# Five- and seven-slot row rings, a 24-tile ring for pair results, a reordered setup and a folded output weight

### What does this kernel compute?

```python
logits = gelu(xf @ router_w1 + router_b1) @ router_w2 + router_b2
topk_p, topk_i = top_k(softmax(logits), 2)           # 2 of 8 experts, weights renormalised
v = 0; integrated = xf
for _ in range(2):
    ctx = concat([integrated, v])
    x_sh, v_sh = inl(gelu(ctx @ shared_w1) @ shared_w2, integrated, v, mu)
    x_r, v_r = sum over the 2 experts of flat_w * inl(gelu(ctx @ w1[e]) @ w2[e], ...)
    # inl: v' = sigmoid(a)*v - softplus(b)*(x - mu);  x' = x + 0.1*sigmoid(g)*v'
    integrated, v = both mixed by sw = sigmoid(shared_weight) and by halt
refined = gelu(integrated @ refine_w1 + refine_b1) @ refine_w2 + refine_b2
out = xf + integration_weight * refined              # then a layer norm
```

### Which lines change?

- The row ring of the first expert-order stage has 5 slots (`B_RING`), that of the second 7 (`D_RING`, four of them in `vs`, which is free then). SP loads 5 quads ahead; POOL gathers 5 quads ahead (`AHEAD`), so that gather q+5 needs the slot of quad q-2.
- The ring of pair results in the refine stage has 24 tiles instead of 8 (16 of them in `vs`). One semaphore a group (`pairs_moved`) replaces one a slot.
- Setup: x of group 0 and the small weights are loaded first; router_w2, halt_w2 and three biases count to `early_in`. POOL's and PE's wait for `late_in` are gone, DVE's first one is for `early_in`. ACT copies w2 at g = 1; DVE splits w2 at g = 2, the biases at g = 3, the refine weights at g = 4. POOL fills the ones.
- The refine weight rf2 and bias are multiplied by 0.5 * integration_weight once. POOL adds bias and residual in `residual(g)`, ahead of time; `take` adds the product to that. In a round `combine2(g+2)` stands ahead of `take(g)`.

```diff
-        CBS, CB2S = 6, 8
+        CBS, CB2S = 6, 24
+        B_RING, D_RING = 5, 7
...
         def xg_it1(q):
-            at = (q % 3) * 2064
+            at = (q % B_RING) * NT * XW
             return xg_flat[:, at:at + NT * XW].rearrange("p (t n) -> p t n", t=NT)
 
         def xg_it2(q):
-            at = (q % 3) * 2064
-            return xg_flat[:, at:at + NT * 2 * D].rearrange("p (t n) -> p t n", t=NT)
+            i = q % D_RING
+            flat, at = (xg_flat, i * NT * 2 * D) if i < 3 else (vs_flat, (i - 3) * NT * 2 * D)
+            return flat[:, at:at + NT * 2 * D].rearrange("p (t n) -> p t n", t=NT)
 
         def cb1(t):
             return view(xg_flat, (t % CBS) * CBW, 2, 2 * D)
 
         def cb2(t):
-            return view(xg_flat, 2048 + (t % CB2S) * 2 * D, 2, D)
+            i = t % CB2S
+            return view(xg_flat, 2048 + i * 2 * D, 2, D) if i < 8 else view(vs_flat, (i - 8) * 2 * D, 2, D)
...
-        EARLY = 1 + 4 + 1 + 2 + 1 + 1 + 1 + 2 + 2 + 1
-        LATE = 1 + 1 + 2 + 2 + 1 + 1 + 2 + 2
+        EARLY = 1 + 2 + 1 + 4 + 1 + 1 + 1 + 2 + 1 + 2 + 2 + 1 + 2
+        LATE = 2 + 2 + 2 + 1 + 1
...
+            load(xs[:, 0:NT, 0:D], x_dram[0], x_full[0])
             load(mu[:], w["mu"].partition_broadcast(P), early_in)
-            load(xs[:, 0:NT, 0:D], x_dram[0], x_full[0])
+            load(wrh[:, :, 0:HID], w["router_w1"].rearrange("(c p) n -> p c n", p=P), early_in)
+            load(wrh[:, :, HID:P], w["halt_w1"].rearrange("(c p) n -> p c n", p=P), early_in)
+            load(w1_32[:, :, E * HID:], w["shared_w1"].rearrange("(c p) h -> p c h", p=P), early_in)
...
+            load(b1_32, w["expert_b1"].rearrange("e h -> (e h)").unsqueeze(0), early_in)
+            load(b2rh[:, 0:E], w["router_b2"].partition_broadcast(P), early_in)
+            load(b2rh[:, E:E + 1], w["halt_b2"].partition_broadcast(P), early_in)
...
+            sync.wait_ge(consts, 1)
+            load(w2rh[0:HID, 0:E], w["router_w2"], early_in)
+            with nc.allow_non_contiguous_dma(reason="a column"):
+                load(w2rh[HID:P, E:E + 1], w["halt_w2"], early_in)
             for g in range(1, GROUPS):
                 load(xs[:, g * NT:(g + 1) * NT, 0:D], x_dram[g], x_full[g])
...
+            load(b2_32[0:E], w["expert_b2"], late_in)
+            load(b2_32[E:E + 1], w["shared_b2"].unsqueeze(0), late_in)
+            load(rf2_32, w["refine_w2"].rearrange("(c p) n -> p c n", p=P), late_in)
+            load(iw_32, w["integration_weight"].partition_broadcast(P), late_in)
...
             def load_sorted(q):
-                if q == 1:
+                if q == 2:
                     sync.wait_ge(ctrl_filled[1], uses(W_B) // 2)
-                if q >= 3:
-                    sync.wait_ge(ew_done, W_B + q - 3 + 1)
-                load(xg_it1(q), quad_rows(xs_dram, q), xg_full[q % 3])
+                if q >= B_RING:
+                    sync.wait_ge(ew_done, W_B + q - B_RING + 1)
+                load(xg_it1(q), quad_rows(xs_dram, q), xg_full[q % B_RING])
 
             def store_results(n, dram, q, width):
                 sync.wait_ge(ew_done, n + 1)
                 sync.dma_start(quad_rows(dram, q), rb[:, n % 2, :, 0:width]).then_inc(rs_stored[n % 2], 16)
 
             for g in range(GROUPS):
-                sync.wait_ge(scattered[g], 16 * 2 * NT)
-            for q in range(3):
+                sync.wait_ge(pairs_moved[g], 16 * 2 * NT)
+            for q in range(B_RING):
                 load_sorted(q)
             for q in range(QUADS):
                 store_results(W_B + q, rs1_dram, q, 2 * D)
-                if q + 3 < QUADS:
-                    load_sorted(q + 3)
+                if q + B_RING < QUADS:
+                    load_sorted(q + B_RING)
...
+            g_.memset(hl_all[HID:P].rearrange("p (g a) n -> p g a n", a=2)[:, :, 1, :], 1.0).then_inc(const_step, 1)
...
 
             g_.tensor_scalar(w1_32[:, KC:, :], w1_32[:, KC:, :], 20.0, None, ALU.mult).then_inc(w1_scaled, 1)
-            pool.wait_ge(late_in, 16 * LATE)
             center(1)
...
             def gather_state(q):
-                if q >= 3:
-                    pool.wait_ge(ew_done, W_D + q - 3 + 1)
+                if q == 3:
+                    pool.wait_ge(ew_done, W_D)
+                if q >= D_RING:
+                    pool.wait_ge(ew_done, W_D + q - D_RING + 1)
                 for t in range(NT):
                     g_.indirect_dma_start(xg_it2(q)[:, t, :], None, xv_dram,
                                           IndirectOffsetOnAxis(ids[:, q * NT + t:q * NT + t + 1], 0)
-                                          ).then_inc(gx_full[q % 3], 16)
+                                          ).then_inc(gx_full[q % D_RING], 16)
 
             for g in range(GROUPS):
                 pool.wait_ge(xv_stored[g], 32)
             pool.wait_ge(comb_done, TILES)
-            for q in range(3):
+            AHEAD = D_RING - 2
+            for q in range(AHEAD):
                 gather_state(q)
             for q in range(QUADS):
                 products(W_D + q, xg_it2(q)[:, :, 0:D])
-                if q + 3 < QUADS:
-                    gather_state(q + 3)
+                if q + AHEAD < QUADS:
+                    gather_state(q + AHEAD)
...
-                                          ).then_inc(cb2_full[t % CB2S], 16)
...
+            def residual(g):
+                pool.wait_ge(x1_full[g % 2], 16 * (g // 2 + 1))
+                g_.tensor_tensor(x1b[g % 2], x1b[g % 2], rf_b2.unsqueeze(1).to_broadcast([P, NT, D]),
+                                 ALU.add).then_inc(x1b_ready, 1)
 
             pool.wait_ge(ew_done, EWS)
             for i in range(2):
                 pool.wait_ge(rs_stored[i], 16 * stores_before(EWS, i))
-            for t in range(CB2S):
+            for t in range(2 * NT):
                 gather2(t)
-            pool.wait_ge(rf_in, 16 * 3)
+            pool.wait_ge(bias2_scaled, 1)
+            residual(0)
             for g in range(GROUPS):
-                for t in range(CB2S + g * NT, min(CB2S + (g + 1) * NT, TILES)):
-                    gather2(t)
-                pool.wait_ge(refined_taken, g + 1)
-                g_.tensor_tensor(res, res, iw.unsqueeze(1).to_broadcast([P, NT, D]),
-                                 ALU.mult).then_inc(refine_step, 1)
-                pool.wait_ge(refine_step, g + 1)
-                pool.wait_ge(x1_full[g % 2], 16 * (g // 2 + 1))
-                g_.tensor_tensor(res, res, x1b[g % 2], ALU.add).then_inc(res_ready, 1)
+                if g + 2 < GROUPS:
+                    for t in range((g + 2) * NT, (g + 3) * NT):
+                        gather2(t)
+                if g + 1 < GROUPS:
+                    residual(g + 1)
...
-                if g == 0:
+                if g == 1:
                     act.wait_ge(late_in, 16 * LATE)
                     s.copy(w2_top[:, 0:E * CTRL].rearrange("p (e n) -> p e n", n=CTRL), w2_32)
                     s.copy(w2_top[:, E * CTRL:], w2s_32).then_inc(w2_high, 1)
...
-            dve.wait_ge(late_in, 16 * LATE)
+            dve.wait_ge(early_in, 16 * EARLY)
...
-                if g == 0:
+                if g == 2:
                     dve.wait_ge(late_in, 16 * LATE)
                     dve.wait_ge(w2_high, 1)
...
-                    for gg in range(GROUPS):
-                        last = v.memset(hl_all[HID:P, 2 * gg + 1, :], 1.0)
-                    last.then_inc(dve_step, 1)
-                    then()
-
+
+                if g == 3:
                     v.tensor_copy(b2_split[:, 0, :], b2_32).then_inc(dve_step, 1)
...
+                if g == 4:
                     rf1_out = rf_split.rearrange("p (a c n) -> p a c n", a=2, c=KC)
                     rf2_out = rf_split2.rearrange("p (a c n) -> p a c n", a=2, c=RC)
+                    v.scalar_tensor_tensor(rf2_32, rf2_32, 0.5, iw_32.unsqueeze(1).to_broadcast([P, RC, D]),
+                                           ALU.mult, ALU.mult).then_inc(dve_step, 1)
+                    then()
...
             def combine2(g):
+                dve.wait_ge(pairs_moved[g], 2 * 16 * 2 * NT)
                 for t in range(g * NT, (g + 1) * NT):
-                    dve.wait_ge(cb2_full[t % CB2S], 32 * (t // CB2S + 1))
...
             def take(g):
                 u = uses(EWS) + g
                 dve.wait_ge(ctrl_filled[u % 2], u // 2 + 1)
+                dve.wait_ge(x1b_ready, g + 1)
                 if g:
                     dve.wait_ge(final_ready, g)
-                v.tensor_tensor(res, slot_ps(u).rearrange("p (t d) -> p t d", d=D),
-                                rf_b2.unsqueeze(1).to_broadcast([P, NT, D]), ALU.add).then_inc(ctrl_freed[u % 2], 1)
+                v.tensor_tensor(res, slot_ps(u).rearrange("p (t d) -> p t d", d=D), x1b[g % 2],
+                                ALU.add).then_inc(ctrl_freed[u % 2], 1)
+
+            def spread_of(g):
+                u = uses(EWS) + g
                 dve.wait_ge(ctrl_freed[u % 2], u // 2 + 1)
```

(13 more changed lines are left out.)

38 lines of the change are left out of this document (13 added, 25 removed).

### Where does the old version spend its time?

The page is one execution under the profiler, slowest core; times in us unless marked ns, Lnnn a source line. Parts: engine busy times, 40 slices in busy tenths (PEclk is TensorE's granted clock), DMA queues, the critical chain, the costliest instruction groups (busy, mean ns, idle before and its releaser), DMA issues.

```text
span 1938.2 us, 21725 instructions
## 1 busy us (share of the span) xinstructions
PE 1109.8 (57%) x6930; PEld 680.5 (35%) x6930; DVE 1021.0 (53%) x1930; ACT 870.4 (45%) x1339; POOL 718.1 (37%) x699
## 2 busy tenths in 40 slices
PE   5778878888882175224454435553655555525555
PEld 3344445445541032013233213332544444413333
DVE  1755655666642435654444447886343433346664
ACT  2054444545461234536566525444654655523333
POOL 5022231233232301743323355535244344346541
PEclk9588998989896566657667767766877777767778
DMA  4935643663406800222333354321122232232321
GB/s 90 142 68 84 105 85 54 105 108 68 56 24 181 241 23 14 99 96 73 125 99 106 113 189 159 130 87 55 44 84 80 66 92 72 66 114 82 90 79 44
DMA packets 151613, 178.72 MB, mean 92 GB/s; under 512 B 33192, under 2 KB 127683, under 8 KB 151374
## 3 DMA queue, kind: packets, MB, share of 16 engines
q1 hardware_dynamic: 134480, 124.71, 28.4%
q0 software_dynamic: 17024, 52.58, 8.8%
HBM read 100.12 MB, written 76.87 MB: 91 GB/s over the span
## 4 chain that ended last, share of the span: by engine, by line
DVE 19%; PE 14%; ACT 11%; DMA 10%; issue 9%; POOL 5%; SPq 2%; POOLq 0%; ACTq 0%; DVEq 0%
PE exp_ps L1917 5%; DMA xg<-xs_dram 5%; PE exp_ps L1939 4%; ACT ct L1442 3%; DMA xg<-xv_dram,ids 3%; POOL xg L1327 2%; ACT ct L1435 2%; DVE xs L1847 2%; DVE xs L1781 2%; DVE vs L1782 2%; DVE ct L1710 2%; DVE rb L1721 2%; PE exp_ps L1989 1%; DVE rb L1719 1%; SPq L1122 1%
## 5 line engine op out<-in xcount | busy, mean ns | idle before, releaser
L561 DVE TENSOR_REDUCE neg_max<-att_ps 128x1 f32<-128x512 f32 (+3 forms) x448 | 217.2, 533 | 74.5 <-PE att_ps L730 72.8
L499 ACT ACTIVATE probs<-att_ps 128x512 f32<-128x512 f32 x320 | 175.7, 610 | 171.5 <-PE att_ps L739 170.6
L1917 PE MATMUL exp_ps<-e_ident,xg 128*128 128x128 f32 x432 | 95.0, 405 | 253.2 <-DMA xg<-xs_dram 114.8
L1389 ACT CAST e_xT<-exp_ps 128x512 f16<-128x512 f32 x172 | 97.7, 591 | 295.2 <-PE exp_ps L1917 294.6
L1296 POOL TENSOR_TENSOR rb<-rb,ct 128x1024 f32<-128x1024 f32 x44 | 106.3, 2416 | 307.1 <-ACT ct L1452 306.8
L729 PE MATMUL att_ps<-k_stack,q_stack 96*128 96x512 bf16 (+3 forms) x512 | 163.1, 360 | 70.0 <-DVE neg_max L561 32.4
L1551 DVE TENSOR_TENSOR e_xT<-exp_ps,e_xT 128x512 f16<-128x512 f32 x172 | 115.1, 689 | 136.5 <-ACT e_xT L1389 135.7
L1917 PEld LDWEIGHTS exp_ps<-e_ident,xg 128*128 128x128 f32 x432 | 82.8, 216 | 259.7 <-DMA xg<-xs_dram 117.2
L2030 PE MATMUL exp_ps<-e_xT,w 128*128 128x128 f16 x432 | 108.9, 262 | 53.1 <-issue 52.9
L1327 POOL DMA_INDIRECT xg<-xv_dram,ids x72 | 71.4, 991 | 183.1 <-DVE rb L1721 165.9
L739 PE MATMUL att_ps<-q_stack,k_stack 98*128 98x512 bf16 (+3 forms) x512 | 125.8, 320 | 9.2 <-DMA q_stack<-max_parts 7.0
(11 more groups left out here) (265 smaller groups left out, 3008.1 us busy)
## 6 DMA issues: line engine op xcount, KB each, us to landing
rs_dram<-rb SPq DMA_DIRECT2D x18, 1024.0 KB, 4.9
parts_dram<-parts SPq DMA_DIRECT2D x48, 256.0 KB, 2.8
q_stack<-parts_dram SPq DMA_DIRECT2D x96, 128.0 KB, 7.0
k_stack<-parts_dram SPq DMA_DIRECT2D x96, 128.0 KB, 10.4
xs_dram<-zeros SPq DMA_DIRECT2D x18, 520.0 KB, 9.6
xg<-xs_dram SPq DMA_DIRECT2D x18, 520.0 KB, 6.0
rs_dram<-rb SPq DMA_DIRECT2D x18, 512.0 KB, 2.9
x_in<-in_L_attn_encodings SPq DMA_DIRECT2D x8, 512.0 KB, 9.7
```

The source lines that it names most:

```text
L499: nc.scalar.activation(probs[:, pair % 4, u, :], src, ACT.Exp).then_inc(free, 1)
L561: return v.tensor_reduce(out, scores, AX.X, ALU.max, negate=True)
L1917: last = t_.transpose(dst[:, t * P:(t + 1) * P], tiles(t), ident[:])
```

### What were the times without the change?

| | us |
|---|---|
| runs | 1933.39, 1942.51, 1945.67 (median 1942.51) |
| profiled execution | 1939.9 |
| its span | 1938.2 |
| busy over the span: PE, DVE, ACT, POOL | 1109.8, 1021.0, 870.4, 718.1 |
| mean granted PE clock | 0.76 of full |

### What did the forecast say?

No engine is full in the expert-order stages; a chain of dependences, with loads issued only when a slot frees, sets the pace. Terms -19.4, -96.5, -30.6 and -35.3 sum to -181.8 us from 1939.9: 1758, median 1760, range 1735 to 1793.

### Did it help?

Change in run time: -9.6%.

| | us |
|---|---|
| changed kernel, 4 runs | 1746.35 to 1756.14, median 1755.03 |
| kernel before, 4 runs beside them | 1933.39 to 1945.67, median 1940.44 |
| ratio | 0.9036, 95% interval [0.9001, 0.9072] |
| profiled execution, its span | 1746.35, 1744.4 |
| busy over the span: PE, DVE, ACT, POOL | 1083.6, 1034.4, 862.8, 720.0 |

What follows compares the result with a forecast made beforehand.

Steps and rivals of the forecast that it cites:

- First expert-order stage, -19.4: Row ring of five, loads issued early: 15 rounds fall from 14.51 to 13.22 us, -19.4 us.
- Second stage, -96.5: Second expert-order stage, ring of seven, gathers five ahead: 15 rounds fall from 20.88 to 14.45 us, -96.5 us (-77 to -107).
- the overhang of 0.7: Second expert stage: POOL's products collide with DVE's velocity, adding 0.7 us per round to 13.75, giving 14.45.
- Rival A: Second expert stage: rounds stay above 15.5 us as the lock delays velocity, store and next tanh; near 1780 us; chance 0.16.
- Rival B: PE gets denser work and keeps full clock; routed hidden matmuls shrink by up to 1.9 us; 1732 us; chance 0.08.
- Rival C: Refine rounds stay near 22 us on the load, residual, gather chain; 1776 us; chance 0.10.
- Rival D: Loads are early, but something else holds expert rounds at 14.5 and 20.9 us; only setup and refine count; 1876; chance 0.04.
- Rival E: Second stage: DVE starves the gathers' descriptor work; 1% slower needs 5.0 us a gather, rounds of 25.6 us; chance 0.02.
- Setup, -30.6: Start of expert part to router Gelu of group 7: waits for late_in gone, group 7 at 714.7 against 745.31; -22 to -36.
- a free round is 10.2 us: Setup: an undisturbed router round was taken as (745.31 - 694.31)/5 = 10.2 us.
- Refine, -35.3: Refine stage: rounds fall from 23.96 to 18.8 us, plus savings at the last group; -35.3 us (-27 to -41).
- what is late next: First expert stage, within 13.22 us: tanh, table load, Ln, table load, Gelu, DVE's hidden-row split behind POOL's product; unpriced.

### Right and wrong, point by point

- **First expert-order stage, -19.4: right.** -19.8 in the trace, 21.7 by undoing it. The control experiment within the old trace (quads loaded ahead against the others) gave the new round to 0.03 us.
- **Second stage, -96.5: right.** -96.7 in the trace, 91.9 by undoing it. Round 14.44 against 14.45: the 13.75 of the earlier trace rows plus the overhang of 0.7, which is (3.17 - 2.25) = 0.9 less some 0.2 for ACT's shorter wait for PE ahead of the Gelu (2.59 us before, 2.36 to 2.44 now). That it came to 0.01 us is luck: the 0.7 was chosen near the low end, not worked out. L1731 stretched in every quad but the last, as said.
- **Rival A** (15.75 us rounds) fell: the velocity ends later, but the store is not waited for. It came up only once the round was 12.8 us.
- **Rival B** (full clock): the granted clock did rise in the second stage, from 0.76 between 1362 and 1703 to 0.90 between 1299 and 1544, but a routed hidden matmul went from a mean of 274 to one of 266 ns only; it was PE's transposes, off the path by then, that went from 397 to 276. The clock's real effect on the change was in the setup, where I hadn't put it.
- **Rival C** (refine rounds of 22 us) fell for this kernel; the chain that it named is there, and holds DVE for 0.75 to 2.23 us in three of the five rounds, whose mean is 18.8. With take ahead of combine the rounds were 22.4, by another mechanism.
- **Rival D** fell with the first two rows. **Rival E** (gathers starved, 5.0 us each) fell by a wide margin: 56 gathers at 0.96 us. The Trainium skill, "SBUF — State Buffer", section "SBUF: two separate sides", has a DMA issued from GpSimd grow from about 620 to 3100 ns beside a `tensor_copy` of VectorE; in this trace the gathers, which lie mostly beside operations that read PSUM, never did (the longest of all 72 took 1.98 us). The same section calls the port that VectorE and GpSimd share an exclusive lock that the other waits out; by that, the trace agrees, with 1.23 to 3.26 us on DVE and 2.34 to 3.22 on POOL, each ending its own length after the other's end.
- **Setup, -30.6: mechanism right, a term mis-sized.** Earlier loads, POOL's and PE's waits gone, the splits spread over groups 1 to 4: the order as such brought 39.1 us between two executions with fast rounds (36.8 without the one slow round left in them), 35.9 by the medians. The term that was mis-sized is "a free round is 10.2 us": I took it from five rounds of an execution in which TensorE's clock was at the lower level in every one of them (granted 0.67; the sixth, ahead of them, took 7.97 us and I left it out), and the changed kernel's profiled execution had 0.93 and rounds of 7.3 to 8.2. Four rounds, 9.3 us of the 15.4 that the stage gained beyond the forecast. Of the other 6.1, 3.2 are group 0, for which the +3.3, +2.3 and +1 charged for loads, collision and casts were together too much (DVE's split of w1 did stretch, from 5.02 to 7.17 us, about the 2.3 charged, so it is in the other two; no run took them apart), and 2.9 the three rounds behind it: 8.55, 10.30 and 13.60 us for the forecast's 10.2, 11.7 and 13.4, of which the last two stand in the prediction without their working. What sets the clock for an execution stays open; the same order of work had both, so it isn't the change. In an execution with slow rounds the kernel is longer, by 4 to 7 us in the four traces that have them. The changed kernel's other three runs, at 1755 to 1756, and one more execution on record at 1752.62 are 6 to 10 us above the profiled one; that they are such is argued, not shown.
- **Refine, -35.3: right within 2 us.** Rounds of 18.8 as forecast; the two-round chain (load, residual, eight gathers, combine) is the one that the trace shows and that gathering three groups ahead removed.
- **What I didn't see**: that the natural round of the first stage, 13.2 us, held 2 us of mutual blocking on the path and some 0.8 of control matmuls at the lower clock level, so that one wait on POOL was worth 62 us, more than the row ring, refine or setup part of the change. It was written in the prediction as "what is late next", with no price.

### What carries over to other kernels?

Rounds whose loads were issued ahead are a free control experiment in the trace of before: their distance, plus what newly collides in them, gave both ring terms to 1 us of the trace, whereas the idle time charged to the load (115 us) was five times what it was worth. Count ring depth in rounds of slack at the consumer, with what stands behind its wait in the queue: five slots did all that seven did and four were slower than three. When DVE and POOL both work on SBUF, look for an operation whose mean is far above its fastest instance and hold the one that isn't urgent; and before calling a round the floor, look at the granted clock in it. A change of PE's waits can come with another level for its next matmuls, and here that cost about as much as the reads it had hidden.

### What did the runs show of the hardware?

- The operations of DVE and POOL on SBUF that are shown here wait for each other whole: 1.23 becomes 3.26 us, 2.34 becomes 3.22, and a DVE operation on half the partitions went from 0.69 to 2.73. DVE's lows, which read PSUM, keep their mean (684 ns a piece in the changed kernel and with the products held).
- TensorE's clock differed between executions of the same order of work, and within one: with POOL's products held, three router rounds were at 10.1 to 10.2 us and one at 8.0. The four router matmuls took 3.75 or 1.96 us after the same wait of 2.40; the same order of work had both. With eight throwaway transposes in that wait they took 1.96 in the round shown, and the program was 15.7 us faster. In the first expert-order stage a control matmul took 608 ns on average behind PE waits of 5.9 us in the round shown, 424 behind 1.9, and 559 behind 3.9.
- Reading four registers from SBUF shows as 2.5 us of issue on PE in the second stage, 1.6 in the first with the products held and 0.3 in the first stage of the changed kernel, where the matmuls ahead were still running. One read behind each control tile left 0.8 us a round in the second stage, whose rounds fell by 0.9; the first stage's rose by 1.0, mostly with the clock of its control matmuls.
